# Reordering one unit's TensorE work in a fused attention and experts kernel, with queries and keys three units ahead

## The edit

A step's TensorE work is put in this order: the maxima round of 512 columns for unit u+1, then the scores of unit u with the 256-column maxima round of unit u+1 between them, then the round of 384 and 128 columns for unit u+2; then the denominators and the values product of unit u-1; then the transposes of the maxima, and the key, query and value projections (of units u+3, u+3 and u+1). Queries and keys have four buffers in place of two (the spare buffers are used), the maxima two. All three maxima rounds use the banks `bd` and `be`; the 256-column round no longer uses two score banks. Keys are projected into the bank that the denominators use, and no longer share the queries' bank. ScalarE and VectorE follow the new order. The prologue projects the queries and keys of units 1 and 2 as well. The experts' normalisation comes in two pieces and not three, and the loop starts one unit earlier.

```diff
-    HEAD = 6
+    HEAD = 5
+    DEEP = 4
...
-        QH = [sb(f"QH{i}", [P, 512], F32R) for i in range(2)]
-        QL = [sb(f"QL{i}", [P, 512], F32R) for i in range(2)]
-        KH = [sb(f"KH{i}", [P, 512], F32R) for i in range(2)]
-        KL = [sb(f"KL{i}", [P, 512], F32R) for i in range(2)]
-        spare = [sb(f"spare{i}", [P, 512], F32R) for i in range(8)]
+        QH = [sb(f"QH{i}", [P, 512], F32R) for i in range(DEEP)]
+        QL = [sb(f"QL{i}", [P, 512], F32R) for i in range(DEEP)]
+        KH = [sb(f"KH{i}", [P, 512], F32R) for i in range(DEEP)]
+        KL = [sb(f"KL{i}", [P, 512], F32R) for i in range(DEEP)]
...
-        mx = sb("mx", [P, TT, DH + 1])
+        mx = [sb(f"mx{i}", [P, TT, DH + 1]) for i in range(2)]
...
-        ROUNDS_X = (((bd, be), ((0, 3),)), ((bd, be), ((0, 2), (384, 0))), ((st[0][0], st[1][0]), ((0, 1),)))
+        ROUND_B, ROUND_A, ROUND_C = ((0, 2), (384, 0)), ((0, 3),), ((0, 1),)
...
+            def step(u, k, prev=True, more=True, far=True):
+                exps(u, k % 2)
                 if prev:
                     reciprocal(u - 1)
                 if more:
                     max_rows(u + 1)
                 if far:
-                    high_keys_of(u + 2, i, bq)
+                    high_keys_of(u + 3, k + 3)
+                    high_queries_of(u + 3, k + 3)
+                if more:
+                    values(u + 1, (k + 1) % ROUND)
 
             high_queries_of(0, 0)
-            high_keys_of(0, 0, bl)
-            step(-1, 7, first=True, prev=False)
+            high_keys_of(0, 0)
+            values(0, 0)
+            high_queries_of(1, 1)
+            high_keys_of(1, 1)
+            max_rows(0)
+            high_keys_of(2, 2)
+            high_queries_of(2, 2)
...
-            def maxima(u, n):
-
-                banks, parts = ROUNDS_X[n]
-                dve.wait_ge(s_x, 3 * u + n + 1)
+                nc.vector.tensor_tensor(KL[k % DEEP][:], bl[:], KH[k % DEEP][:].bitcast(F32), ALU.subtract).then_inc(v_k, 1)
+
+            def maxima(n, i, parts):
+
+                dve.wait_ge(s_x, n)
                 dve.sem_inc(v_turn, 1)
-                for h, src in enumerate(banks):
+                for h, src in enumerate((bd, be)):
                     for c0, j in parts:
                         w = P * (j + 1)
                         last = nc.vector.tensor_tensor_reduce(
                             out=src[:, c0:c0 + w], in0=src[:, c0:c0 + w], in1=neg_qk[:, 512 - w:512], scale=1.0,
-                            scalar=-3.0e38, op0=ALU.add, op1=ALU.max, accum_out=mx[:, j, h * DH:h * DH + 1])
+                            scalar=-3.0e38, op0=ALU.add, op1=ALU.max, accum_out=mx[i][:, j, h * DH:h * DH + 1])
                 last.then_inc(v_x, 1)
 
             def invert(u):
@@ -604,21 +605,21 @@
                 nc.vector.scalar_tensor_tensor(out=yT[:, p, b * T:(b + 1) * T], in0=by[:], scalar=-1.0,
                                                in1=scratch[:], op0=ALU.mult, op1=ALU.mult).then_inc(v_n, 1)
 
-            def step(u, k, r, norm=True, more=True, far=True):
+            def step(u, k, r, norm=True, more=True, near=True, far=True):
                 i = k % 2
                 if more:
-                    maxima(u + 1, 0)
-                    maxima(u + 1, 1)
-                    maxima(u + 1, 2)
-                if far:
-                    low_queries_of(u + 2, i)
+                    maxima(3 * (u + 1) + 2, 1 - i, ROUND_A)
+                    maxima(3 * (u + 1) + 3, 1 - i, ROUND_C)
+                if near:
+                    maxima(3 * (u + 2) + 1, i, ROUND_B)
+                    low_queries_of(u + 2, k + 2)
                 if norm:
                     invert(u - 1)
                     invert_more(u - 1)
                     kp = (k - 1) % ROUND
                     normalise(u - 1, 2 * (r if k else r - 1) + kp % 2, kp // 2)
                 if far:
-                    low_keys_of(u + 2, i, bq)
+                    low_keys_of(u + 3, k + 3)
...
-            step(-1, 7, -1, norm=False)
+            maxima(1, 0, ROUND_B)
+            maxima(2, 0, ROUND_A)
+            maxima(3, 0, ROUND_C)
+            low_queries_of(1, 1)
+            low_keys_of(1, 1)
+            maxima(4, 1, ROUND_B)
             choose()
+            low_keys_of(2, 2)
...
-            def project_k(k, dst):
+            def project_k(k):
                 c = slice(k // 2 * T, (k // 2 + 1) * T)
                 for n, (w, xx) in enumerate(((2, xh), (2, xl), (3, xh))):
-                    last = mm(dst[:], w_qk[:, k % 2, w, :], xx[:, c], start=n == 0, stop=n == 2)
+                    last = mm(bl[:], w_qk[:, k % 2, w, :], xx[:, c], start=n == 0, stop=n == 2)
                 last.then_inc(s_k, 1)
...
-            def scores(u, i):
-
-                pe.wait_ge(a_m, u + 1)
-                pe.wait_ge(v_q, u + 1)
-                pe.wait_ge(v_k, u + 1)
-                for g, (bank_n, parts, _, _) in enumerate(GROUPS):
-                    if g == 1 and (not isinstance(u, int) or u > 1):
-                        pe.wait_ge(v_r, u - 1)
-                    if g == 2:
-                        pe.wait_ge(a_e, 6 * u + 2)
-                    for c0, j in parts:
-                        w = T - P * j
-                        k = slice(j * P, (j + 1) * P)
-                        for n, (left, right) in enumerate(((KH[i], QH[i]), (KH[i], QL[i]), (KL[i], QH[i]), (minus, mrow))):
-                            kk = slice(0, P) if left is minus else k
-                            for h in range(2):
-                                last = mm(st[h][bank_n][:, c0:c0 + w], left[HALF[h], kk], right[HALF[h], T - w:T],
-                                          start=n == 0, stop=n == 3)
-                                if n == 3 and (c0, j) == parts[-1]:
-                                    last.then_inc(s_st, 1)
-
-            def max_round(i, n):
-                banks, parts = ROUNDS_X[n]
+            def score_tile(i, j, bank_n, c0, signal):
+                w = T - P * j
+                k = slice(j * P, (j + 1) * P)
+                for n, (left, right) in enumerate(((KH[i], QH[i]), (KH[i], QL[i]), (KL[i], QH[i]), (minus, mrow))):
+                    kk = slice(0, P) if left is minus else k
+                    for h in range(2):
+                        last = mm(st[h][bank_n][:, c0:c0 + w], left[HALF[h], kk], right[HALF[h], T - w:T],
+                                  start=n == 0, stop=n == 3)
+                        if n == 3 and signal:
+                            last.then_inc(s_st, 1)
+
+            def max_round(i, parts):
                 for c0, j in parts:
                     w = P * (j + 1)
-                    for h in range(2):
-                        last = mm(banks[h][:, c0:c0 + w], QH[i][HALF[h], j * P:(j + 1) * P], KH[i][HALF[h], 0:w],
+                    for h, dst in enumerate((bd, be)):
+                        last = mm(dst[:, c0:c0 + w], QH[i][HALF[h], j * P:(j + 1) * P], KH[i][HALF[h], 0:w],
                                   start=True, stop=True)
                 last.then_inc(s_x, 1)
 
-            def turn_max():
+            def turn_max(i):
                 for j in range(TT):
-                    last = nc.tensor.transpose(bm[0:DH + 1, j * P:(j + 1) * P], mx[:, j, :], ident[:])
+                    last = nc.tensor.transpose(bm[0:DH + 1, j * P:(j + 1) * P], mx[i][:, j, :], ident[:])
                 last.then_inc(s_m, 1)
 
             def pv(k, j):
@@ -818,77 +812,102 @@
                     last = mm(bl[h * DH:(h + 1) * DH, P:T], ones[:], PS[i][h][:], start=True, stop=True)
                 last.then_inc(s_l, 1)
 
-            def step(u, k, r, first=False, prev=True, more=True, far=True):
-                i = k % 2
-                kn, kf, kp = (k + 1) % ROUND, (k + 2) % ROUND, (k - 1) % ROUND
+            def step(u, k, r, prev=True, more=True, near=True, far=True):
+                i, d = k % 2, k % DEEP
+                kn, kf, kp = (k + 1) % ROUND, (k + 3) % ROUND, (k - 1) % ROUND
                 rn = r if k < ROUND - 1 else r + 1
-                rf = r if k < ROUND - 2 else r + 1
-                if not first:
-                    scores(u, i)
-                if first:
-                    project_v(kn)
-                    columns()
-                    logits()
-                    pe.wait_ge(v_fold, 5)
+                rf = r if k < ROUND - 3 else r + 1
+
                 if more:
-                    pe.wait_ge(a_q, u + 2)
-                    pe.wait_ge(a_k, u + 2)
-                    max_round(1 - i, 0)
-                if more and not first:
-                    if kn == 0:
-                        pe.wait_ge(d_wv, 16 * rn)
-                    if prev and not (isinstance(u, int) and u < 2):
-                        pe.wait_ge(v_n, u - 1)
-                    project_v(kn)
+                    pe.wait_ge(v_x, 3 * (u + 1) + 1)
+                    max_round((d + 1) % DEEP, ROUND_A)
+                pe.wait_ge(a_m, u + 1)
```

(194 more changed lines are left out.)

## What the kernel has to compute

```python
xn = _layernorm(x, axis=-1)                       # x: (4, 512, 128)
# attention: 16 heads of 64
kv = (xn @ w_kv_down) @ w_kv_up
k, v = kv[..., :HD], kv[..., HD:]                 # HD = 1024
q = xn @ w_q
att = jnp.einsum('bqhd,bkhd->bhqk', q, k) * HEAD_SIZE ** (-0.5)
att = jax.nn.softmax(jnp.where(causal, att, -jnp.inf), axis=-1)
y = jnp.einsum('bhqk,bkhd->bqhd', att, v).reshape(Bx, Tx, HD)
attn = y @ w_out
# experts: 8, the one with the largest logit is used, hidden size 32
top1 = jnp.argmax(xt @ Wg.T, axis=-1)
h = jax.nn.gelu((xhat * s_e + b_e) @ w1 + bb1, approximate=False)
y = y + (top1 == eid)[:, None] * (h @ w2 + bb2)   # over the experts
x = x + attn + y
```

## Where the time went without the edit

| | before |
|---|---|
| time, median of 3 runs | 415.78 us (415.49 to 416.39) |
| time of the profiled execution | 414.25 us |
| its span | 412.5 us |
| PE busy | 388.1 us (94%) |
| PE weight loads busy | 264.1 us (64%) |
| DVE busy | 293.5 us (71%) |
| ACT busy | 246.1 us (60%) |
| POOL busy | 219.6 us (53%) |
| chain that ended last | PE 72%, DVE 14%, issue 6%, ACT 5% |

### One profiled run, no edit

The page is one execution under the profiler, slowest core; times in us unless marked ns, Lnnn a source line. Parts: engine busy times, 40 slices in busy tenths (PEclk is TensorE's granted clock), DMA queues, the critical chain, the costliest instruction groups (busy, mean ns, idle before and its releaser), DMA issues.

```text
span 412.5 us, 8593 instructions
## 1 busy us (share of the span) xinstructions
PE 388.1 (94%) x2828; PEld 264.1 (64%) x2828; DVE 293.5 (71%) x848; ACT 246.1 (60%) x467; POOL 219.6 (53%) x357
## 2 busy tenths in 40 slices
PE   1988799999999999999999999999999998999996
PEld 0577566666666666666666666666666665744674
DVE  4865696888777777777777777777777776386874
ACT  1714466666666666666666666666666665784771
POOL 4011565666666666666666666666666666641431
PEclk9966899999999999999999999999999999999999
DMA  8200000001000000020000000210000000200011
GB/s 234 55 2 0 0 2 3 0 2 52 26 2 2 2 2 2 0 76 0 0 0 0 0 0 0 85 42 0 0 0 0 0 2 1 82 22 2 16 35 51
DMA packets 11290, 8.23 MB, mean 20 GB/s; under 512 B 1506, under 2 KB 9860, under 8 KB 11268
## 3 DMA queue, kind: packets, MB, share of 16 engines
q1 hardware_dynamic: 11124, 7.88, 6.2%
q10 hardware_dynamic: 144, 0.07, 0.1%
HBM read 4.54 MB, written 1.05 MB: 14 GB/s over the span
## 4 chain that ended last, share of the span: by engine, by line
PE 72%; DVE 14%; issue 6%; ACT 5%; DMA 1%; SPq 0%; DVEq 0%; ACTq 0%
PE by L810 16%; PE st L786 16%; PE bd L796 6%; PE bq L755 5%; ACT PR L403 5%; PE st L818 5%; DVE be L584 5%; PE st L802 5%; DVE bd L584 3%; PE st L817 3%; PE st L939 3%; PE st L945 2%; PE st L940 2%; DVE mx L584 2%; PE st L796 1%
## 5 line engine op out<-in xcount | busy, mean ns | idle before, releaser
L307 POOL TENSOR_SCALAR_AFFINE_SELECT PR<-PR 128x256 f32<-128x256 f32 x128 | 49.4, 410 | 125.5 <-ACT PR L403 125.5
L584 DVE CUSTOM_DVE_ANT_0 bd<-bd,neg_qk 128x512 f32<-128x512 f32 (+2 forms) x96 | 48.5, 533 | 79.0 <-PE be L796 55.6
L403 ACT ACTIVATE PR<-st 128x512 f32<-128x512 f32 (+1 forms) x192 | 87.2, 530 | 21.9 <-PE st L786 21.7
L810 PE MATMUL by<-PR,VS 128*64 128x256 f32 (+3 forms) x512 | 74.5, 433 | 0.0
L311 POOL TENSOR_TENSOR PS<-PR 128x384 f32<-128x384 f32 x64 | 64.2, 1003 | 5.3
L810 PEld LDWEIGHTS by<-PR,VS 128*64 128x64 f32 x512 | 38.4, 137 | 44.2 <-issue 40.0
L584 DVE CUSTOM_DVE_ANT_0 be<-be,neg_qk 128x512 f32<-128x512 f32 (+2 forms) x96 | 50.5, 554 | 0.0
L786 PE MATMUL st<-QH,KH 64*128 64x512 f32 (+3 forms) x256 | 47.4, 366 | 2.9 <-ACT mrow L397 0.7
L317 POOL TENSOR_TENSOR PS<-PS,PR 128x256 f32<-128x256 f32 x64 | 47.0, 735 | 5.0
L397 ACT ACTIVATE mrow<-st 65x512 fp32r<-65x512 f32 x32 | 19.0, 594 | 50.8 <-PE st L802 50.8
L786 PE MATMUL st<-QL,KH 64*128 64x512 f32 (+3 forms) x256 | 42.4, 326 | 0.0
(11 more groups left out here) (232 smaller groups left out, 815.3 us busy)
## 6 DMA issues: line engine op xcount, KB each, us to landing
w_qk<-w_later SPq DMA_DIRECT2D x3, 512.0 KB, 3.1
yT<-in_L_attn_x_dram SPq DMA_DIRECT2D x4, 256.0 KB, 3.8
yT<-in_L_attn_w_kv_up_dram SPq DMA_DIRECT2D x4, 256.0 KB, 6.9
w_v<-w_later SPq DMA_DIRECT2D x3, 256.0 KB, 2.5
yT<-in_L_attn_w_q_dram SPq DMA_DIRECT2D x1, 512.0 KB, 7.2
w_later<-in_L_attn_w_out_dram SPq DMA_DIRECT2D x1, 512.0 KB
PR<-in_L_attn_x_dram SPq DMA_DIRECT2D x2, 256.0 KB, 3.0
VS<-in_L_attn_x_dram SPq DMA_DIRECT2D x2, 256.0 KB, 3.9
```

What stands on the lines that cost most here:

```text
L307: nc.gpsimd.affine_select(out=blocks, in_=blocks, compare_op=ALU.is_ge, fill=0.0, base=0, pattern=[[0, 2], [1, P]], channel_multiplier=-1) ...
L403: nc.scalar.activation(PR[i][h][:, c0:c0 + w], st[h][bank_n][:, 0:w], ACT.Exp).then_inc(a_e, 1)
L584: last = nc.vector.tensor_tensor_reduce(out=src[:, c0:c0 + w], in0=src[:, c0:c0 + w], in1=neg_qk[:, 512 - w:512], scale=1.0, scalar=-3.0e3 ...
L810: last = mm(by[h * DH:(h + 1) * DH, P * j:T], VS[s][:, j, i * P + h * DH:i * P + (h + 1) * DH], PR[i][h][:, c0:c0 + w], start=j == 0, stop ...
```

## Forecast, written ahead of the run

TensorE was taken to set the time, busy nearly throughout at full clock. A unit falling 10.1 - 0.6 = 9.5 us saves 18 us over about 30 units, the prologue returns about 1: 399 us, range 391 to 409.

## On the chip

The edit cost 2.0% of the run time.

| | before | after |
|---|---|---|
| time, median | 415.76 us (415.49 to 416.39, 4 runs) | 423.19 us (422.24 to 424.21, 4 runs) |
| ratio | 1 | 1.0204 (95% interval 1.0172 to 1.0237) |
| profiled execution, its span | 414.25 us, 412.5 us | 424.21 us, 422.5 us |
| PE, DVE, ACT, POOL busy | 388.1, 293.5, 246.1, 219.6 us | 385.7, 298.7, 246.2, 224.7 us |

The change made the kernel 7.4 us slower.

What follows compares the result with a forecast made beforehand.

Steps and rivals of the forecast that it cites:

- the 18 us that it had counted on: Whole steady stretch: 10.1 - 0.6 = 9.5 us per unit, over about 30 units, saves 18 us.
- VectorE's 7.1 us a unit: VectorE in the steady stretch: its 7.1 us of work per unit (70.56 of 100 us) fits into 9.5.
- gains of 0.9 us: TensorE's steady unit: about 0.2 + 0.35 + 0.25 us back, and perhaps 0.1 before the last score tile.
- 0.3 us for new waits: Maxima rounds sharing bd and be: waiting for VectorE's reductions, 0.7 us each, then another 0.9, costs perhaps 0.3 us.
- The wait for VectorE behind the query projection: Before the second maxima round: about 0.35 us in the old order, counted as won back.
- the wait for mrow behind the key projection: Before the scores: 0.25 us, won back by bringing mrow forward by two projections.
- The wait for the exponentials ahead of the last score tile: Before the last score tile: 0.2-0.3 us waiting for ScalarE in the old order, perhaps 0.1 won back.
- gaps of 0.2, 0.35 and 0.25 us: Extra time read before the value projection, the second maxima round and the scores, all counted as won back.
- their wait at no more than 0.2 us: Denominators, now directly behind the scores: they wait for the fourth exponential, no more than 0.2 us.
- two of five: TensorE's array shape changes in a unit: the new order takes out two of five.
- The rival in the forecast: Score rounds and normalisation chain through VectorE outlasts TensorE's work: 10.3 us per unit, about 421 us; slower had chance 0.07.
- The prologue: Before the first scores: two more projections, partly at a low clock, give back about 1 us.

## Afterwards

### Why the prediction was wrong

The forecast was 399 us, from 10.1 down to 9.5 us a unit; measured were 423.2 us against 415.8. Two steps failed. The forecast put nothing for the units in which VectorE has work that is done only once; that makes the kernel slower, by 8.2 us. And its steady unit did not become 0.6 us shorter but 0.07 us longer; that is the larger part of the distance from 399 us, the 18 us that it had counted on.

**The main cause of the loss was not in the forecast.** It set VectorE's 7.1 us a unit, an average over the steady stretch, against a unit of 9.5 us. But in units 2, 4 and 5 VectorE has work that is done only once: statistics, a Newton step and sixteen normalised tiles of 128 by 128. It stands between the last work of one unit and the first maxima of the next. Before the change VectorE idled there for 1.98 us in a steady unit, because TensorE issued the first maxima round behind all scores, and then had two projections to do before it needed the answer. After the change that round is issued ahead of the scores and its answer is needed in the middle of them; VectorE's idle time at that place is 0.68 us. A block of 3.5 us then held TensorE for 2.81 us, the two others for 1.5 and 1.3 us. Those waits are 5.6 of the 9.9 us by which the three units (13.07, 14.19 and 13.11 us) together exceed 10.17 each. The other 4.3 us lie behind the waits, between the 384-column round and the transposes: 5.22, 5.04 and 5.48 us in place of 3.80. There the clock was lower: in the 4 us behind the longest wait the granted clock was 0.66 (0.82, then 0.50, which is the lower level of 1.2 GHz in place of 2.4), and the denominators' first group took 0.70 us in place of 0.45. With this one-off work left out the changed kernel took 414.5 us and the clock stayed at 1.00 there; left out of the kernel before it changed nothing (415.0 against 414.3 us, ratio 0.9995, 0.997 to 1.002). So one and the same work costs the new order 8.2 us (2.0%, by the ratios to the kernel before, 1.0204 and 1.0006) and the old one nothing.

The Trainium skill says in "TensorE: Matmul & The Clock Gate", section "What's actually happening", that the default state is throttled and that activity releases the throttle. This trace agrees: 1.00, then 0.66 behind a wait of 2.81 us, then 0.92 and 1.00 once the matmuls ran on.

**The steady unit: gains of 0.9 us less 0.3 us for new waits; measured were 0.6 less 0.7.** Here are the segments of TensorE's unit, each from its start to the next one's start, in both timelines:

| segment | before | after |
|---|---|---|
| scores | 2.94 us | 3.12 us |
| three maxima rounds | 0.33 + 0.60 | 0.34 + 0.23 + 0.62 |
| value projection | 0.81 | 0.80 |
| query projection, to what follows | 0.92 | 0.70 |
| denominators | 0.92 | 0.89 |
| values product | 2.26 | 2.29 |
| transposes | 0.40 | 0.41 |
| key projection, to what follows | 0.93 | 0.78 |
| unit | 10.11 | 10.18 |

The wait for VectorE behind the query projection and the wait for mrow behind the key projection are gone, as forecast: 0.37 us together. The wait for the exponentials ahead of the last score tile is gone too (0.36 us from the matmul ahead of it before, 0.11 after). That is 0.6 us in place of 0.9, since part of the gain was never there: the forecast read gaps of 0.2, 0.35 and 0.25 us at the value projection, the second maxima round and the scores, but by the start times of the kernel before they are 0.10, 0.23 and 0.15 us above the pace of 0.23 us.

Against it stand 0.7 us where the forecast had 0.3. Scores and maxima together take 0.44 us more than they did, in spite of the 0.24 us saved in them. All three maxima rounds now go through one pair of banks, so each waits until VectorE has read the one before: 0.2 us in the scores and 0.37 us behind them; the 256-column round, which now stands alone behind a wait, takes 0.23 us to the next matmul in place of 0.12; and the denominators wait for the fourth of the six exponentials that ScalarE takes of a unit. These costs overlap. In the run that halved VectorE's reductions on two of the rounds, with TensorE's work unchanged, a unit fell from 10.17 to 9.86 us and the time from 414.5 to 404.7. Both waits for VectorE were gone, but only the first gave its 0.3 us (the 0.2 us and the restart), because the denominators cannot start before the fourth exponential, and wait for it in both kernels.

**The steady unit does gain, but not in a loop.** Written out without a loop, and without the one-off work, the new order takes 9.96 us a unit and 409.3 us in all; the old order written out takes 10.1 us and 415.6. In the loop the new order takes 10.17, the old one 10.11. The difference lies at one place: the denominators start 0.24 us after the fourth exponential has ended inside the loop, and 0.05 us after it outside or written out. The forecast put their wait at no more than 0.2 us, left it out of its sum, and counted handovers at one price in every form of the code.

**Shape changes.** The forecast took two of five out, which is what the order does. TensorE enters the projections once and leaves them once. The starts in the kernel before show that a change costs 0.10 to 0.15 us: the first value projection matmul stands 0.33 us behind the maxima round ahead of it, where 0.23 us is the pace of a 512-column matmul, and the denominators stand 0.27 us behind a 256-column round, whose pace is 0.12. A start behind a wait costs as much without any change of shape (0.23 in place of 0.12 us at the 256-column round), so the new wait in the scores takes half of this gain back. The Trainium skill, "TensorEngine Tiling (Array Packing)", section "Tiling Modes", says that a change of tiling mode drains TensorE; this trace agrees as far as each such change shows a gap, though a start behind a wait shows the same gap.

**The rival in the forecast** was one closed chain through VectorE, of the rounds around the scores and the normalisation, at 10.3 us a unit and 421 us. Its numbers came close (10.17 and 423.2), but by luck. The rounds do wait for VectorE, but in a steady unit the normalisation held nothing: the value projection follows the query projection at the pace of 0.23 us. And units 6 to 28 give only 1.4 us of the loss.

**The prologue** was put at 1 us. It is 3.5 us longer up to the first scores, and the first two units give 3.8 us back. Both kernels project queries and keys of a later unit in each of these two, so it is not that less is left to do; what the traces show is shorter waits and a higher clock. Before, TensorE waited 2.49 us for the maxima in unit 0, and the granted clock was 0.50 in the window from 34 to 38 us and 0.70 from 46 to 50; after, the waits for VectorE in unit 0 are 0.35, 0.21 and 1.13 us and the clock is 1.00 from 38 us on, up to the block at unit 2.

### What to carry to other kernels

Before a step is moved forward, look at the idle time of the engine that answers it, in the steady stretch and also in the few iterations that carry one-off work: a gap that looks like waste may be what hides that work. Count the gain of removed drains against each new round trip between two engines over the same buffer, with the reader's full time in it, and ask what waits next when that one is gone. Where an engine starts right behind a wait, with no slack, the cost of that handover inside a loop counts as well, and it can be read by comparing peeled iterations with those in the loop.

### What the runs showed of the hardware

TensorE's denominators started 0.24 us after the end of ScalarE's exponential in a loop and 0.05 us after it with the loop written out; over a unit of the new order this form cost 0.2 us (10.17 against 9.96), and nothing in the order with slack (10.11 against 10.10). VectorE's reductions started 0.58 to 0.59 us after the start of the 256-column round in both forms. Waits of TensorE as short as 1.3 and 1.5 us were followed by a lower granted clock: behind the first of them the windows of 4 us show 0.86 and 0.71, behind the second 0.67 and 0.90, and the clock was back at 1.00 within the unit.
